# Small attention on a block-diagonal context tile, with the mask added by a matmul and the product on GpSimd

## The chip, the cores and the metric

The kernel runs on one NeuronCore of a Trainium2 chip. The metric is the device time of one execution in microseconds. In the profile PE is TensorE's matmul, PEld its weight load, DVE is VectorE, ACT ScalarE, POOL GpSimd and SP the engine that issues most DMAs.

## What is computed

The network has four layers, each a cross attention to a context `ctx_512` (16 batches, 1500 rows of 64 numbers) and a feed-forward part, over an `x` of 16 batches, 56 rows and 256 numbers. The change is in the attention of the third layer, called L2. There the sequence has only 56 rows, the mask is causal, so only the first 56 rows of the context count:

```
qp = q @ Wq.T
kv = latent_kv @ Wkv_expand.T
k, v = jnp.split(kv, 2, axis=-1)
scores = jnp.einsum('bhqd,bhkd->bhqk', qh, kh) * inv_sqrt_d
causal = jnp.tril(jnp.ones((sq, sk), dtype=bool))
scores = jnp.where(causal, scores, jnp.finfo(scores.dtype).min)
attn = jax.nn.softmax(scores, axis=-1)
out = jnp.einsum('bhqk,bhkd->bhqd', attn, vh)
return out @ Wout.T
```

There are 16 heads of 16 numbers, and everything is in 32 bit floats.

## The kernel before

`network` (L2038) runs eight stages one after the other. Each stage is a block of five engine programs with hand-written waits on semaphores; where a block or a `cleanup_on_exit` ends, all engines meet at a barrier. So stages do not overlap, and inside one stage the order on each engine is the order in which its program is written.

The stage `small_attention` (L2069) has two parts. `project_small` (L1764) first loads four weights from SP's queue (`early`, L1778 to L1782) inside `layer_norm` (L233), then folds the query and key weights together and projects, so that `net.q2` (128 partitions, 16 batches, 448 columns) holds queries that can be multiplied with the context itself: partitions 0 to 63 belong to one half of the heads, 64 to 127 to the other, and the 448 columns are 8 heads by 56 queries. Its matmuls at L1799 (transposes of the output weight), L1804, L1811 and L1823 are quoted in the rows below.

`attend_small` (L1857) then works batch by batch. SP loads the batch's context block twice side by side into `lat` (L1908) and its queries into `q` (L1909), four buffers deep, waiting for the values of an older batch. For one batch the steps are:

- TensorE transposes the doubled context (L1916), ScalarE copies it to `latT` (L2001).
- TensorE makes the scores with 8 matmuls (L1935): 64 rows (one half of the partitions), 112 weight columns (two heads of 56 queries), 56 moving columns.
- VectorE adds the mask (`masked`, L1968), takes the maximum of each row (`peak`, L1977) and subtracts it (`gap`, L1983); ScalarE makes the exponential (`e`, L2011); VectorE sums it (`total`, L1965), takes the reciprocal (`inv`, L1974) and multiplies (`prob`, L1980).
- TensorE transposes the probabilities of a head pair at a time, 8 transposes of 112 rows by 56 columns (L1927); ScalarE copies them (`probT`, L2007).
- TensorE multiplies with the values, 2 matmuls of 56 rows, 64 weight columns and 448 moving columns, each to its own half of the output partitions (L1944); ScalarE copies the result to `net.cT` (L2014).

TensorE's order within one step (L1922 on) is: transposes of batch b-2, scores of b, values of b-2, context transpose of b+1:

```
for n in range(NB2):
    a, m = n // 4, n % 4
    last = nc.tensor.transpose(ps_t[0:S, a, m * QB2:(m + 1) * QB2], prob[:, w % 2, n, :], net.ident[0:QB2, 0:QB2])
...
for a in (0, 1):
    for n in range(NB2 // 2):
        last = nc.tensor.matmul(ps_s[0:QB2, u % 2, a, n * S:(n + 1) * S], q[a * DC:(a + 1) * DC, u, n * QB2:(n + 1) * QB2],
                                latT[a * DC:(a + 1) * DC, u % 2, :], start=True, stop=True)
```

VectorE interleaves the front of batch b (mask, peak, gap) with the back of batch b-1 (total, reciprocal, product). GpSimd has nothing to do in the stage. After it, `add_attention` (L1064) multiplies `net.cT` with the output weights (L1105).

Lines of other stages that the rows below quote: L415 is a matmul of the first layer's query projection, L1524 the product of the expert layers on GpSimd, L123 a product of the rotation of the context on GpSimd, L1050 a memset on GpSimd in the large attention, L994 the last operation of the large attention.

Of the kernel before, what the change touches and what calls it, by code (L numbers as in the profile page):

```python
# [7 lines left out]
F32 = mybir.dt.float32  # L8
F32R = mybir.dt.float32r
U32 = mybir.dt.uint32  # L10
ALU = mybir.AluOpType
# [3 lines left out]
P = 128  # L15
# [217 lines left out]
def layer_norm(net, tag, early, fold_pe=None, fold_act=None, fold_dve=None):  # L233
# [3 lines left out]
    with nc.cleanup_on_exit(), ExitStack() as ctx:  # L237
# [17 lines left out]
        @block.sync  # L255
        def _(sp):
            early(sp)

# [1505 lines left out]
def project_small(net):  # L1764
# [3 lines left out]
    with nc.cleanup_on_exit(), ExitStack() as ctx:  # L1768
# [9 lines left out]
        def early(sp):  # L1778
# [3 lines left out]
            sp.dma_start(wo[:], net.inp["L2_xattn_Wout"].rearrange("(z p) d -> p z d", p=P)).then_inc(w_in, 16)  # L1782

        layer_norm(net, "L2n", early)
# [72 lines left out]
def attend_small(net):  # L1857
# [3 lines left out]
    with nc.cleanup_on_exit(), ExitStack() as ctx:  # L1861
        sb, ps, sem = phase_tools(net, ctx, "L2a")
        NB = 4
        q = sb("q", [P, NB, CH])
        lat = sb("lat", [S, NB, 2, DC])
        latT = sb("latT", [P, 2, S])
        mask = sb("mask", [QB2, S])
        masked, gap = sb("masked", [QB2, 2, NB2, S]), sb("gap", [QB2, 2, NB2, S])
        peak, e = sb("peak", [QB2, 2, NB2]), sb("e", [QB2, 2, NB2, S])
        total, inv, prob = sb("total", [QB2, 2, NB2]), sb("inv", [QB2, 2, NB2]), sb("prob", [QB2, 2, NB2, S])  # L1870
        probT = sb("probT", [S, 2, NQ])
        ps_l, ps_s = ps("ps_l", [P, 512]), ps("ps_s", [P, 2, 2, 512])
        ps_t, ps_v = ps("ps_t", [P, 2, 512]), ps("ps_v", [P, 512])
        mask_in, loaded = sem("mask_in"), [sem(f"loaded{u}") for u in range(NB)]
        waited, l_mm, l_out = sem("waited"), sem("l_mm"), sem("l_out")
        s_mm = sem("s_mm")
        masked_done = sem("masked_done")
        peak_done, total_done, inv_done = sem("peak_done"), sem("total_done"), sem("inv_done")
        gap_done = sem("gap_done")
        exp_done = sem("exp_done")  # L1880
        prob_done = sem("prob_done")
        t_mm = sem("t_mm")
        t_out = sem("t_out")
        v_mm = sem("v_mm")
        v_out = sem("v_out")
        block = ctx.enter_context(nc.Block())

        def over_batches(eng, step):


            step(0, 0, 0, True, False)
            step(1, 1, 0, True, False)
            with eng.Fori(0, (B - NB) // NB) as it:
                for u in range(NB):
                    step(NB * it + u + 2, (u + 2) % NB, it + (u + 2) // NB, True, True)
# [228 lines left out]
```

## Time and profile before

| | |
|---|---|
| time, median of 3 runs | 2601.43 us (2601.0 to 2603.98) |
| time of the profiled execution | 2592.42 us |
| its span | 2590.7 us |
| mean granted TensorE clock | 0.921 |
| PE busy | 2385.9 us (92%) |
| PEld busy | 1701.5 us (66%) |
| DVE busy | 1554.0 us (60%) |
| ACT busy | 1081.5 us (42%) |
| POOL busy | 1275.4 us (49%) |

The busy shares are averages over stages that do not overlap. The granted clock is given as a share of 2.4 GHz; it takes two levels, 0.50 (1.2 GHz) and 1.00, and a stretch that shows a value between them held both. A matmul's record runs from its issue to its modelled end, and records overlap, so the price of a matmul in a row of them is the distance from start to start. A matmul of 32 bit floats appears as two records, a transpose as one.

### The profile page before, as it was taken

Reading aid. Unit: us, or ns where it says so; the run is one execution under the profiler, and the core shown is the slowest. Engines: PE = TensorE matmul, PEld = TensorE weight load, DVE = VectorE, ACT = ScalarE, POOL = GpSimd, SP = SyncE. Lnnn points to the kernel's source line nnn. Section 1 sums busy time; section 2 is a strip of 40 time slices with the busy share of each in tenths; the row PEclk is TensorE's granted clock in tenths of the full one; section 3 lists DMA queues with packets and bytes.
Section 4 is the critical chain, followed back from the end, with each engine's and each line's share of the span. In section 5 each row is a group of like instructions: output and inputs, shape, how many; then the busy total and the mean of one; then the engine's idle time right before and its main releaser. Section 6 shows DMA issues by size and latency. Waiting matters only on the chain. (4 is left out here: it accounts for less than half of the span.)

```text
span 2590.7 us, 35542 instructions
## 1 busy us (share of the span) xinstructions
PE 2385.9 (92%) x12167; PEld 1701.5 (66%) x12167; DVE 1554.0 (60%) x1790; ACT 1081.5 (42%) x2118; POOL 1275.4 (49%) x729
## 2 busy tenths in 40 slices
PE   7899999985999989899999978896898999999878
PEld 5666666655999956566666656566665666666568
DVE  3578888844444467666767644443576676767334
ACT  3455565542444422144545521223321454545345
POOL 0078878850333335377777720001254577777413
PEclk9899999987999999799999987567998899999979
DMA  4222222202344412223232100102221322222023
GB/s 124 66 66 67 68 58 67 65 3 57 95 116 118 121 54 60 49 56 76 62 76 62 43 7 11 47 19 77 82 68 24 72 71 68 70 69 57 1 84 110
DMA packets 142054, 166.14 MB, mean 64 GB/s; under 512 B 69242, under 2 KB 114452, under 8 KB 141924
## 3 DMA queue, kind: packets, MB, share of 16 engines
q1 hardware_dynamic: 141924, 164.45, 25.1%
q8 instruction: 76, 1.25, 0.2%
q14 instruction: 54, 0.44, 0.1%
HBM read 130.06 MB, written 19.66 MB: 58 GB/s over the span
## 5 line engine op out<-in xcount | busy, mean ns | idle before, releaser
L983 DVE TENSOR_REDUCE L_neg_max<-L_ps_max 128x1 fp32r<-128x1500 f32 x327 | 561.5, 1717 | 304.8 <-PE L_ps_max L817 302.7
L1058 POOL TENSOR_TENSOR L_total<-L_total,L_prob 125x896 f32<-125x896 f32 x288 | 621.9, 2159 | 40.8 <-POOL L_total L1058 0.4
L941 ACT ACTIVATE L_prob<-L_ps_s 125x448 f32<-125x448 f32 x864 | 400.7, 563 | 316.4 <-PE L_ps_s L851 316.2
L849 PE MATMUL L_ps_s<-L_q,L_k_all 128*125 128x448 f32 x864 | 319.1, 369 | 0.0
L1058 POOL TENSOR_TENSOR L_total<-L_prob 125x896 f32<-125x896 f32 x48 | 109.5, 2281 | 287.0 <-ACT L_prob L941 287.0
L817 PE MATMUL L_ps_max<-L_k_all,L_q 128*128 128x500 f32 x747 | 230.1, 417 | 12.2 <-DVE L_neg_max L983 8.2
L851 PE MATMUL L_ps_s<-net_h_high,L_k_low 65*125 65x448 f32 x624 | 229.2, 367 | 0.0
L1058 POOL TENSOR_TENSOR L_total<-L_total,net_hT 125x896 f32<-125x896 f32 x96 | 209.2, 2179 | 13.4 <-POOL L_total L1058 0.5
L817 PEld LDWEIGHTS L_ps_max<-L_k_all,L_q 128*128 128x128 f32 x747 | 135.2, 194 | 107.1 <-issue 77.0
L851 PE MATMUL L_ps_s<-net_h_high,net_h_low 65*125 65x448 f32 x528 | 197.5, 374 | 0.0
L1524 POOL TENSOR_TENSOR L0f_hid<-L0f_prod,L0f_gate 128x448 f32<-128x448 f32 x72 | 89.3, 1246 | 208.9 <-DVE L0f_prod L1496 208.9
L941 ACT ACTIVATE net_hT<-L_ps_s 125x448 f32<-125x448 f32 x288 | 136.7, 564 | 96.7 <-PE L_ps_s L851 96.7
L849 PEld LDWEIGHTS L_ps_s<-L_q,L_k_all 128*125 128x125 f32 x864 | 163.2, 189 | 20.6 <-issue 2.1
L989 DVE RECIPROCAL L_tot<-L_tot 128x448 f32<-128x448 f32 x48 | 141.2, 2942 | 25.3 <-ACT L_tot L948 25.3
L851 PEld LDWEIGHTS L_ps_s<-net_h_high,L_k_low 65*125 65x125 f32 x624 | 117.0, 187 | 13.1
L1204 POOL MEMSET L2r_one_rows<- 2x896 f32 x1 | 0.8, 834 | 253.0 <-POOLq L1068 253.0
L860 PE MATMUL L_ps_v<-L_prob,rope_kv 125*64 125x448 f32 x576 | 118.8, 547 | 0.0
L1416 PE MATMUL L0f_ps_h<-net_h_high,L0f_high 128*128 128x448 f32 x288 | 106.6, 370 | 4.3 <-DVE L0f_low L1487 4.3
L851 PEld LDWEIGHTS L_ps_s<-net_h_high,net_h_low 65*125 65x125 f32 x528 | 101.7, 193 | 11.8
L1416 PE MATMUL L0f_ps_h<-net_h_low,L0f_high 128*128 128x448 f32 x288 | 106.6, 370 | 0.0
L1416 PE MATMUL L0f_ps_h<-net_h_high,L0f_low 128*128 128x448 f32 x288 | 106.2, 369 | 0.0
L860 PE MATMUL L_ps_v<-L_prob,L_kv 125*64 125x448 f32 x512 | 106.1, 545 | 0.0
(437 smaller groups left out, 4878.8 us busy)
## 6 DMA issues: line engine op xcount, KB each, us to landing
L0f_gate<-gates SPq DMA_DIRECT2D x72, 224.0 KB
L_k_all<-kv_high SPq DMA_DIRECT2D x40, 375.0 KB
net_h_high<-L_q SPq DMA_DIRECT2D x48, 224.0 KB, 2.8
L3f_gate<-gates SPq DMA_DIRECT2D x16, 448.0 KB
net_cT<-in_L_xattn_Wq SPq DMA_DIRECT2D x24, 256.0 KB, 2.9
net_cT<-in_L_xattn_Wo SPq DMA_DIRECT2D x48, 128.0 KB, 2.3
rope_raw<-in_ctx SPq DMA_DIRECT2D x16, 375.0 KB
kv_rows<-rope_kv SPq DMA_DIRECT2D x16, 375.0 KB
```

Of the source, the lines that this page charges most:

```text
L817: last = nc.tensor.matmul((ps_s if apart else ps_max)[:, c, 0:MC], net.q[:, b, j * P:(j + 1) * P], k_all[b % 3][:, c * MC:(c + 1) * MC], s ...
L849: nc.tensor.matmul(ps_s[0:KP, (n - 1) % 4, 0:CH], k_all[b % 3][:, t * KP:(t + 1) * KP], net.q[:, b, c * CH:(c + 1) * CH], start=True, stop ...
L851: nc.tensor.matmul(ps_s[0:KP, (n - 1) % 4, 0:CH], k_low[b % NL][:, t * KP:(t + 1) * KP], q_max[b % 2][:, c * CH:(c + 1) * CH], start=False ...
L860: last = nc.tensor.matmul(ps_v[c * DC:(c + 1) * DC, 0:CH], kv[b % NV][:, t, :], prob[(TL * b + t) % NP][:, c * CH:(c + 1) * CH], start=(t ...
L941: nc.scalar.activation(prob[(TL * b + t) % NP][:, c * CH:(c + 1) * CH], ps_s[0:KP, (halves(b, t, c) - 1) % 4, 0:CH], ACT.Exp).then_inc(exp ...
L983: nc.vector.tensor_reduce(neg_max[b % 2][:, j:j + 1], three, AX.XY, ALU.max, negate=True).then_inc(max_done, 1)
L989: nc.vector.reciprocal(tot[:], tot[:]).then_inc(inv_done, 1)
L1058: nc.gpsimd.tensor_tensor(total[b % 2][:], prob[TL * b % NP] if t == 1 else total[b % 2][:], prob[(TL * b + t) % NP], ALU.add).then_inc(po ...
L1204: nc.gpsimd.memset(one_rows[:], 1.0).then_inc(ones_set, 1)
L1416: last = nc.tensor.matmul(ps_h[:, NU * c + n, 0:CH], w1_of(w)[:, u, n, k, :], h[:, k, c * CH:(c + 1) * CH], start=(k == 0 and j == 0), sto ...
L1524: nc.gpsimd.tensor_tensor(hid[:, c], prod[:, c] if up else act_out[:, c], gate[:, u, c * CH:(c + 1) * CH], ALU.mult).then_inc(hid_done, 1)
```

## The change

The context is put once into a tile `net.lat` of 112 partitions, 16 batches and 128 columns: rows 0 to 55 hold it in columns 0 to 63, rows 56 to 111 in columns 64 to 127, and the rest is zero. GpSimd writes the zeros and SP loads all batches with two DMAs, both inside the layer norm of `project_small`. With that tile the scores of a batch are 4 matmuls of 128 rows, 112 weight columns and 112 moving columns, the probabilities are turned by 4 transposes of 112 by 112, and the values are one matmul of 112 rows, 128 weight columns and 448 moving columns. The mask is widened once to 448 columns and is written into PSUM by a single-pass matmul with the identity, onto which the scores accumulate. The product with the reciprocal goes from VectorE to GpSimd. `net.q2` is read directly, the loops over batches are written out, transposes lag by 3 batches and values by 4. The semaphores of the new loads are cleaned up at the end of `small_attention` by an outer `cleanup_on_exit`.

```diff
+            sp.wait_ge(net.lat_zero, 1)
+            for a in (0, 1):
+                sp.dma_start(net.lat[a * S:(a + 1) * S, :, a * DC:(a + 1) * DC],
+                             net.inp["ctx_512"][:, 0:S, :].rearrange("b s d -> s b d")).then_inc(net.lat_in, 16)
+
+        def zero_latents(pool):
+            nc.gpsimd.memset(net.lat[:], 0.0).then_inc(net.lat_zero, 1)
+
+        layer_norm(net, "L2n", early, pool_work=zero_latents)
...
         @block.sync
         def _(sp):
             sp.dma_start(mask[:], net.inp["causal"]).then_inc(mask_in, 16)
-            with sp.Fori(0, B // NB) as it:
-                for u in range(NB):
-                    b = NB * it + u
-
-                    sp.wait_ge(v_mm, b + 1)
-                    for a in (0, 1):
-                        sp.dma_start(lat[:, u, a, :], net.inp["ctx_512"][b, 0:S, :]).then_inc(loaded[u], 16)
-                    sp.dma_start(q[:, u, :], net.q2[:, b, :]).then_inc(loaded[u], 16)
...
+            def turn_context(b):
+                if b >= 2:
+                    pe.wait_ge(l_out, b - 1)
+                nc.tensor.transpose(ps_l[:, b % 2, 0:W], net.lat[:, b, :], net.ident[0:W, 0:W]).then_inc(l_mm, 1)
+
+            def scores(b):
+                if b >= 2:
+                    pe.wait_ge(gap_done, b - 1)
+                nc.tensor.matmul(ps_s[0:W, b % 2, 0:CH], net.ident_r[0:W, 0:W], mask_r[:].rearrange("p n a s -> p (n a s)"),
+                                 start=True, stop=False, skip_group_check=True)
+                pe.wait_ge(l_out, b + 1)
+                for n in range(NG):
+                    last = nc.tensor.matmul(ps_s[0:W, b % 2, n * W:(n + 1) * W], net.q2[:, b, n * W:(n + 1) * W], latT[b % 2][:],
+                                            start=False, stop=True, skip_group_check=True)
+                last.then_inc(s_mm, 1)
+
+            def turn_probs(b):
+                pe.wait_ge(prob_done, b + 1)
+                if b >= 2:
+                    pe.wait_ge(t_out, b - 1)
+                for n in range(NG):
+                    last = nc.tensor.transpose(ps_t[0:W, b % 2, n * W:(n + 1) * W], prob[b % 3][:, n * W:(n + 1) * W], net.ident[0:W, 0:W])
+                last.then_inc(t_mm, 1)
+
+            def values(b):
+                pe.wait_ge(t_out, b + 1)
+                if b >= 2:
+                    pe.wait_ge(v_out, b - 1)
+                nc.tensor.matmul(ps_v[:, b % 2, 0:CH], net.lat[:, b, :], probT[b % 2][:], start=True, stop=True).then_inc(v_mm, 1)
+
+            pe.wait_ge(net.lat_in, 32)
+            turn_context(0)
+            pe.wait_ge(mask_done, 1)
+            for b in range(B + VLAG):
+                if b < B:
+                    scores(b)
+                if b + 1 < B:
+                    turn_context(b + 1)
+                if 0 <= b - TLAG < B:
+                    turn_probs(b - TLAG)
+                if b >= VLAG:
+                    values(b - VLAG)
...
+            dve.wait_ge(mask_in, 16)
+            nc.vector.tensor_copy(mask_r[:].rearrange("p n a s -> p (n a) s"), mask[:].unsqueeze(1).to_broadcast([W, 2 * NG, S])).then_inc(mask_done, 1)
+            for b in range(B + 1):
+                if b < B:
                     dve.wait_ge(s_mm, b + 1)
+                    nc.vector.tensor_reduce(peak[:, b % 2], groups(ps_s[0:W, b % 2, 0:CH]), AX.X, ALU.max).then_inc(peak_done, 1)
                     dve.wait_ge(peak_done, b + 1)
+                    if b >= 2:
+                        dve.wait_ge(exp_done, b - 1)
+                    nc.vector.tensor_tensor(groups(gap[b % 2][:]), groups(ps_s[0:W, b % 2, 0:CH]), wide(peak[:, b % 2]),
+                                            ALU.subtract).then_inc(gap_done, 1)
+                if b:
+                    v = b - 1
+                    dve.wait_ge(exp_done, v + 1)
+                    nc.vector.tensor_reduce(total[:, v % 2], groups(e[v % 3][:]), AX.X, ALU.add).then_inc(total_done, 1)
+                    dve.wait_ge(total_done, v + 1)
+                    if v >= 2:
+                        dve.wait_ge(prob_done, v - 1)
+                    nc.vector.reciprocal(inv[:, v % 2], total[:, v % 2]).then_inc(inv_done, 1)
+
+        @block.gpsimd
+        def _(pool):
+            for b in range(B):
+                pool.wait_ge(inv_done, b + 1)
+                if b >= 3:
+                    pool.wait_ge(t_mm, b - 2)
+                nc.gpsimd.tensor_tensor(groups(prob[b % 3][:]), groups(e[b % 3][:]), wide(inv[:, b % 2]), ALU.mult).then_inc(prob_done, 1)
...
+            for b in range(B + VLAG):
+                if b + 1 < B:
+                    turn_context(b + 1)
+                if b < B:
+                    act.wait_ge(gap_done, b + 1)
+                    if b >= 3:
+                        act.wait_ge(prob_done, b - 2)
+                    nc.scalar.activation(e[b % 3][:], gap[b % 2][:], ACT.Exp).then_inc(exp_done, 1)
...
+                    nc.scalar.activation(probT[v % 2][:], ps_t[0:W, v % 2, 0:CH], ACT.Copy).then_inc(t_out, 1)
...
+                    nc.scalar.activation(net.cT[:, :, v * S:(v + 1) * S], groups(ps_v[:, v % 2, 0:CH]), ACT.Copy).then_inc(v_out, 1)
...
         def small_attention():
             with ExitStack() as own:
+                own.enter_context(nc.cleanup_on_exit())
                 net.q2 = own.enter_context(nc.sbuf_tensor("L2_q2", [P, B, CH], F32))
+                net.lat = own.enter_context(nc.sbuf_tensor("L2_lat", [2 * S, B, 2 * DC], F32))
```

## Rows read from the trace of the kernel before

**Rows 1.** Timeline, start of the small attention: start us, duration us, engine, line, operation.

```profile
1620.21 0.33 SPq L1901 DMA_DIRECT2D L2a_mask<-in_causal  x1
...
1621.82 0.54 SPq L1909 DMA_DIRECT2D L2a_q<-L_q  x1
...
1624.24 0.32 PE L1916 MATMUL L2a_ps_l<-net_ident,L2a_lat 56*128 56x56 f32 x1 [5.42 <-DMA L2a_q<-L_q]
```

**Rows 2.** Timeline, the exits of the large and of the small attention.

```profile
575.50 0.63 DVE L994 TENSOR_TENSOR net_cT<-L_raw,L_tot 128x448 f32<-128x448 f32 x1
...
577.48 2.90 PE L1105 MATMUL L0o_ps_o<-net_m,net_cT 128*128 128x256 f32 x6 [5.58 <-PEq L2061]
...
1727.74 0.54 ACT L2014 ACTIVATE net_cT<-L2a_ps_v 128x448 f32<-128x448 f32 x1 [1.94 <-PE L2a_ps_v L1944]
...
1729.10 9.43 PE L1105 MATMUL L2o_ps_o<-net_m,net_cT 128*128 128x256 f32 x32 [1.40 <-PEq L1861]
```

**Rows 3.** Windows: stretch, us, busy of each engine, granted clock, DMA share, GB/s.

```profile
1636.00:1714.00 78.00, 77.63 (x366) 50.48 (x365) 38.26 (x78) 25.01 (x51) 0.00 (x0) 0.50 0.12 40
```

**Rows 4.** Timeline of TensorE's matmuls, one batch of the small attention.

```profile
1640.31 2.53 PE L1935 MATMUL L2a_ps_s<-L2a_latT,L2a_q 64*112 64x56 f32 x16
...
1642.77 1.76 PE L1944 MATMUL L2a_ps_v<-L2a_probT,L2a_lat 56*64 56x448 f32 x4
...
1644.46 0.35 PE L1916 MATMUL L2a_ps_l<-net_ident,L2a_lat 56*128 56x56 f32 x1
...
1644.84 1.67 PE L1927 MATMUL L2a_ps_t<-net_ident,L2a_prob 112*56 112x112 f32 x8
...
1646.43 2.53 PE L1935 MATMUL L2a_ps_s<-L2a_latT,L2a_q 64*112 64x56 f32 x16
```

**Rows 5.** Groups by form, 1560 to 1720 us: busy us, mean ns, then idle before.

```profile
L1977 DVE TENSOR_REDUCE L2a_peak<-L2a_masked 112x8 f32<-112x448 f32 x16 | 9.9, 620 | 0.0
...
L1980 DVE TENSOR_TENSOR L2a_prob<-L2a_e,L2a_inv 112x448 f32<-112x448 f32 x15 | 9.2, 616 | 0.0
L2011 ACT ACTIVATE L2a_e<-L2a_gap 112x448 f32<-112x448 f32 x15 | 8.5, 564 | 0.5 <-DVE L2a_gap L1983 0.5
...
L2014 ACT ACTIVATE net_cT<-L2a_ps_v 128x448 f32 x12 | 6.5, 543 | 34.5 <-PE L2a_ps_v L1944 34.5
...
L1974 DVE RECIPROCAL L2a_inv<-L2a_total 112x8 f32<-112x8 f32 x15 | 2.9, 193 | 0.0
```

**Rows 6.** Timeline of TensorE at the upper clock, first layer's projection and this layer's.

```profile
49.01 1.97 PE L415 MATMUL L0p_ps_a<-L0p_c_sb,L0p_bt_sb 96*128 96x64 f32 x16
...
1602.39 0.36 PE L1823 MATMUL L2p_ps_a<-net_h_low,L2p_a_high 128*128 128x448 f32 x1
...
1602.60 0.37 PE L1823 MATMUL L2p_ps_a<-net_h_high,L2p_a_low 128*128 128x448 f32 x1
```

**Rows 7.** Groups by form, GpSimd, whole span.

```profile
L1524 POOL TENSOR_TENSOR L0f_hid<-L0f_prod,L0f_gate 128x448 f32<-128x448 f32 x72 | 89.3, 1246 | 208.9 <-DVE L0f_prod L1496 208.9
...
L123 POOL TENSOR_TENSOR rope_turned<-rope_raw,rope_sin 125x384 f32<-125x384 f32 x16 | 20.6, 1287 | 80.8 <-DMA rope_raw<-in_ctx 55.0 <-POOLq L237 25.8
...
L1050 POOL MEMSET L_k_low<- 1x1500 f32 x4 | 5.3, 1341 | 0.0
```

**Rows 8.** Timeline of TensorE, the projection of the small attention.

```profile
1583.40 3.48 PE L1799 MATMUL L2p_ps_t<-net_ident,L2p_wo 128*16 128x128 f32 x16
...
1586.80 3.98 PE L1804 MATMUL L2p_ps_a<-L2p_wk,L2p_wq 16*128 16x64 f32 x32
...
1590.71 7.09 PE L1811 MATMUL L2p_ps_t<-L2p_woT,L2p_wv 16*64 16x256 f32 x32
```

**Rows 9.** Windows of one microsecond in the same stretch, columns as in rows 3.

```profile
1584.00:1585.00 1.00, 1.00 (x7) 0.62 (x6) 0.87 (x2) 0.59 (x2) 0.00 (x0) 0.50 0.00 0
...
1587.00:1588.00 1.00, 1.00 (x10) 1.00 (x11) 1.00 (x1) 0.00 (x0) 0.00 (x0) 1.00 0.00 0
...
1591.00:1592.00 1.00, 1.00 (x6) 0.47 (x5) 0.55 (x1) 0.91 (x2) 0.00 (x0) 0.50 0.00 0
```

More of the change, by code:

```diff
@@ L230, in load_first, with layer_norm @@
         self.load(sp, 1, 1)
-def layer_norm(net, tag, early, fold_pe=None, fold_act=None, fold_dve=None):
+def layer_norm(net, tag, early, fold_pe=None, fold_act=None, fold_dve=None, pool_work=None):
     nc = net.nc
@@ L257, in _ @@
             early(sp)
+        @block.gpsimd
+        def _(pool):
+            if pool_work:
+                pool_work(pool)
         @block.vector
@@ L1862, in attend_small @@
         sb, ps, sem = phase_tools(net, ctx, "L2a")
[L1863 to L1885, printed above, removed]
-        block = ctx.enter_context(nc.Block())
[L1888 to L1893, printed above, removed]
-                for u in range(NB):
-                    step(NB * it + u + 2, (u + 2) % NB, it + (u + 2) // NB, True, True)
-            for b in range(B - NB + 2, B + 2):
-                step(b, b % NB, b // NB, b < B, True)
+        NG, W = H // 4, 2 * S
@@ new lines, in attend_small @@
+        TLAG, VLAG = 3, 4
+        latT = [sb(f"latT{i}", [P, W]) for i in (0, 1)]
+        mask, mask_r = sb("mask", [W, S]), sb("mask_r", [W, NG, 2, S], F32R)
+        gap = [sb(f"gap{i}", [W, CH]) for i in (0, 1)]
+        e, prob = [sb(f"e{i}", [W, CH]) for i in range(3)], [sb(f"prob{i}", [W, CH]) for i in range(3)]
+        peak, total, inv = sb("peak", [W, 2, H // 2]), sb("total", [W, 2, H // 2]), sb("inv", [W, 2, H // 2])
+        probT = [sb(f"probT{i}", [W, CH]) for i in (0, 1)]
+        ps_l, ps_s, ps_t, ps_v = (ps(n, [P, 2, 512]) for n in ("ps_l", "ps_s", "ps_t", "ps_v"))
@@ new lines, in attend_small, with groups @@
+        mask_in, mask_done = sem("mask_in"), sem("mask_done")
+        l_mm, l_out, s_mm, t_mm, t_out, v_mm, v_out = (sem(n) for n in ("l_mm", "l_out", "s_mm", "t_mm", "t_out", "v_mm", "v_out"))
+        peak_done, gap_done, exp_done, total_done, inv_done, prob_done = (
+            sem(n) for n in ("peak_done", "gap_done", "exp_done", "total_done", "inv_done", "prob_done"))
+        block = ctx.enter_context(nc.Block())
+        def groups(ap):
+            return ap.rearrange("p (n s) -> p n s", s=S)
@@ L1899, in _, with wide @@
+        def wide(ap):
+            return ap.unsqueeze(2).to_broadcast([W, H // 2, S])
         @block.sync
```

103 lines of the change are left out of this document (14 added, 89 removed).

## The prediction

> **What bounds the kernel now.** The small attention is a stage of its own between two barriers, so I first read its start and its end in the timeline. Its first instruction is the mask's DMA at 1620.21 us [rows 1], its last the copy that ends at 1728.28, and TensorE's first matmul of the next stage starts at 1729.10, after waiting for the barrier at the stage's exit [rows 2]. That is 108.9 us in which no other stage runs; what the stage loses, the end of the program moves by.
>
> Next, the windows view of the steady part: in the 78 us from 1636 to 1714 TensorE is busy 77.63 us at a granted clock of 0.50, VectorE 38.26, ScalarE 25.01, GpSimd nothing [rows 3]. So TensorE sets the pace, at its lower level of 1.2 GHz although it never rests. The timeline of TensorE alone shows one batch: scores at 1640.31, again at 1646.43, a period of 6.12 us [rows 4]. Its pieces, from start to start: scores 2.46 (16 records, two for each of 8 matmuls), values 1.69 (4 records), context transpose 0.38, probability transposes 1.59 (8 records). One VectorE pass over 112x448 takes 0.62 us, ScalarE's about 0.55 [rows 5].
>
> **The change, part by part.** Prices at the lower clock come from these pieces. A transpose with 112 moving columns takes 1.59/8 = 0.20 us, about two cycles for a column, so 448 such columns take some 0.75 us.
>
> Scores: 4 matmuls of 128 rows by 112 weights with 112 moving columns, so 8 records. Bounds: 0.154 us (2.46/16, today's narrower record) to 0.20; I take 0.19, since the moving columns are those of the transpose: 1.5 us. Values: one matmul, two records of 448 columns. Today four such records fit in 1.69 us, because two run beside each other on separate column halves; so the bounds are 0.85 and 1.5, and I take 1.5, as nothing is left to run beside. Four probability transposes instead of eight: 0.8; the context transpose, now 112 columns: 0.2. The mask's matmul is single-pass: L1823 needs 0.21 us for 448 columns at the upper clock [rows 6], 0.38 at the lower. With five hand-overs of 0.04 the period at the lower clock is **4.6 us**.
>
> At the upper clock everything halves except where weights limit it: L415, with 128 weight columns and only 64 moving ones, needs 1.97/16 = 0.123 us a record [rows 6], so 112 columns need about 0.11. Scores 0.88, five transposes 0.55, values 0.76, mask 0.21, hand-overs 0.2: **2.6 us** (2.4 to 2.9).
>
> VectorE loses the mask's addition and the product and keeps peak, gap and total at 0.62 plus about 0.03 each, and the reciprocal at 0.2: 2.2 us a batch. ScalarE keeps three passes of some 0.55 and the small copy: under 2.0. Both stay under 2.6 and hide behind TensorE, except while TensorE has no transposes or values to do: in the first four batches VectorE paces, 2.2 us each.
>
> The product on GpSimd is 112x448 with one broadcast operand. Nothing like it ran there before; the nearest row, L1524 at 128x448, has 1.25 us; L123's 1.287 for 384 elements would give 1.50, the upper bound [rows 7]; I take 1.2. GpSimd's queue is empty in this stage, and the product has from the reciprocal of a batch to its transposes three batches later, so under 2.6 us it costs nothing but its own length in the tail. (GPSIMD Engine Reference of the Trainium skill, Engine selection, would leave this product on VectorE, since a two-input elementwise operation takes about twice as long on GpSimd. The rows agree on the price, 1.25 against 0.62 us. By the rule's advice VectorE would carry 2.8 us a batch and set the pace, some 2.5 us more over the twelve batches.)
>
> The loads: per batch the two latent loads and q's DMA go, and with them SP's waits. The latents now load once, from the layer norm's SP queue behind four weight loads and a wait for GpSimd's memset. At L1050's 1.341 us for 1500 columns [rows 7] the 2048 columns take 1.8 us; behind the wait are only the two loads themselves. They must land by 1620; the norm's SP queue runs at 1565, so 50 us of projection cover them. If they did not land in time, TensorE would start late by just that.
>
> Start: mask issue at 1620.21, its landing, the widening copy of 0.62, then scores. Today q is issued at 1621.82 and lets TensorE go at 1624.24, 2.4 us later [rows 1]; less the queue's own part, mask plus copy make the first scores start about 2.8 us after the stage's start. Tail after the last scores: peak and gap 1.3, exponential 0.56, total and reciprocal 0.85, product 1.2, transposes 0.67 with the pipeline's end, copy 0.55, values 0.97, copy 0.55, hand-overs 0.45: 7.1 (8.2 at the lower clock). Exit: 0.82 us today; the added outer cleanup is what the large attention already has, where the last operation ends at 576.13 and the next stage's TensorE starts at 577.48 [rows 2]: 1.35, so 0.5 more.
>
> **The sum**, at the upper clock from the fifth batch on: 2.8 + 4 x 2.2 + 12 x 2.6 + 7.1 + 1.35 = 51.2 us in place of 108.9, a gain of 57.7. The profiled execution took 2592.42 us (span 2590.7), the median of the runs is 2601.43, 9 us above; I take the gain off the median: **2544 us**. The output projection behind the stage starts at the lower clock today (L1105: 32 records in 9.43 us, 0.295 each [rows 2], where 256 columns at the upper level would need 0.21); if the stage hands over a raised clock, up to 2.6 us more are gained.
>
> **The clock, on which it hangs.** Three stretches of a TensorE that never rests [rows 8, 9]: transposes with all 128 rows (L1799) run at 0.50 at 1584, and by 1587 the clock reads 1.00; then L1804, of 16 rows and 64 moving columns, runs, and by 1591 it reads 0.50; L1811, 16 rows on two column halves, stays there. In today's attention scores and values use 64 and 56 rows. So in these stretches 1.00 came after unbroken work on all 128 rows, and 0.50 went with unbroken work on some of them. In the new kernel every matmul has 112 or 128 rows, and at the lower clock TensorE would be the pace and hardly rest. That is why I expect the clock to rise. (The page TensorE: Matmul & The Clock Gate of the Trainium skill, Part 4, says a transpose does not count as busy for the raised clock; by that rule a fifth of the new period would speak against a rise, which is the first rival below. L1799's stretch, nothing but transposes before 1.00, disagrees with it.)
>
> **Rivals.**
> 1. The clock stays at 0.50, because a fifth of the period (1.0 of 4.6 us) is transposes and the early batches leave gaps. For: this stage has read 0.50 all through; against: L1799. 2.8 + 8.8 + 12 x 4.6 + 8.2 + 1.35 = 76.4: gain 32.5, 2569 us. Chance 0.12.
> 2. It alternates: once raised, weight loads fill more of each score record (0.11 against 0.09 of streaming), as with L1804, whose clock fell again [rows 8, 9]. Against: those are 16 rows, these 128. Equal shares make 2/(1/2.6 + 1/4.6) = 3.3 us a batch: gain 49, 2552 us. Chance 0.15.
> 3. Slower than before: GpSimd's product becomes the pace. It decides above the period at which the stage is as long as now, (108.9 - 2.8 - 7.1 - 1.35)/16 = 6.1 us, that is 13.6 ns an element, where L1524 shows 2.8 and L123 3.4 [rows 7]. At 7 us, with a tail longer by the same 5.8: 2.8 + 16 x 7 + 12.9 + 1.35 = 129, 20 us slower, 2621. Only an unknown cost of the broadcast operand speaks for it. Chance 0.02.
> 4. The change does not do what it says at the start: the latents land after 1620, so that TensorE waits as it does for q now. 5 us late would make 2549. For: the runs of 256 bytes; against: 50 us of cover. Chance 0.05.
>
> **How the numbers follow.** The forecast, raised clock from about the fifth batch, has 0.66. Its own bounds: a period of 2.4 to 2.9 (-2.4 to +3.6 over twelve batches), the next stage's clock (-2.6), GpSimd at 1.5 (+0.3), a rise two batches later (+4): 2539 to 2552. The range takes in the alternating and the late-load case with their own scatter, **2536 to 2562**, and leaves out rivals 1 and 3, 0.14 of the chance, and some edges. About 0.2%, 5 us, is what a measurement of this kernel can tell from no change. All cases but the third are faster by more than that: faster 0.97, same 0.01, slower 0.02.
>
> **What would show it.** Right: the windows view reads 1.00 from some 8 us after the stage's start, scores follow each other at about 2.6 us, TensorE is over 85% busy there, VectorE's peak waits for the scores and not the reverse, and the next stage's first matmul comes some 51 us after the mask's DMA. Wrong: a clock of 0.50 with a period near 4.6; TensorE waiting for the product or for the probabilities' copy; scores longer than 0.9 us at clock 1.00; a first scores matmul that waits for the latents' DMA. The GpSimd product over 2.6 us would break the sum by itself.

## The result and the profile after

The changed kernel takes 2535.73 us (median of 4 runs, 2528.56 to 2542.12) where the kernel before takes 2601.22 in the same session (4 runs, 2592.69 to 2603.98): a ratio of 0.9758, with a 95% interval of 0.9735 to 0.978. The forecast was 2544, with a range of 2536 to 2562.

| profiled execution | before | after | difference |
|---|---|---|---|
| time, us | 2592.42 | 2528.56 | -63.9 |
| span, us | 2590.7 | 2526.8 | -63.9 |
| up to the mask's DMA | 1620.21 | 1620.87 | +0.7 |
| stage (mask's DMA to the next stage's first matmul) | 108.89 | 45.87 | -63.0 |
| from there to the end | 861.6 | 860.06 | -1.5 |

So the time went where the change was made, and the stage that follows gained a little. Start and end of the stage in the timeline of after (start, duration, engine, line, operation); they answer to [rows 1] and [rows 2]:

```profile
1620.87 0.33 SPq L1898 DMA_DIRECT2D L2a_mask<-in_causal  x1
...
1620.92 0.29 PE L1905 MATMUL L2a_ps_l<-net_ident,L_lat 112*128 112x112 f32 x1 [1.44 <-PEq L1773]
...
1622.62 0.39 DVE L1948 CAST L2a_mask_r<-L2a_mask 112x448 fp32r<-112x448 f32 x1 [2.48 <-DMA L2a_mask<-in_causal]
...
1623.07 0.72 PE L1910 MATMUL L2a_ps_s<-L2a_mask_r,net_ident_r 112*112 112x448 f32 x1 [1.86 <-DVE L2a_mask_r L1948]
...
1664.99 0.54 ACT L2001 ACTIVATE net_cT<-L2a_ps_v 128x448 f32<-128x448 f32 x1 [0.39 <-PE L2a_ps_v L1930]
...
1666.74 7.14 PE L1110 MATMUL L2o_ps_o<-net_m,net_cT 128*128 128x256 f32 x32 [1.78 <-PEq L2049]
```

TensorE waits only for the mask: the context's transpose is done at 1621.2, the mask lands and is widened by 1623.0. The latents' DMAs were issued at 1567.95, long before. At the other end the next stage's 32 records take 7.14 us in place of 9.43.

The windows view, two microseconds each and then the steady part, answers to [rows 3] (busy time of TensorE, its weight loads, VectorE, ScalarE and GpSimd, then the granted clock, DMA share, GB/s):

```profile
1616.00:1620.00 4.00, 3.48 (x18) 2.86 (x16) 2.20 (x4) 0.00 (x0) 0.00 (x0) 1.00 0.00 0
1620.00:1622.00 2.00, 0.29 (x1) 0.14 (x1) 0.14 (x1) 0.27 (x1) 0.00 (x0) 0.90 0.06 9
1622.00:1624.00 2.00, 0.93 (x4) 0.87 (x5) 0.39 (x1) 0.00 (x0) 0.00 (x0) 0.50 0.02 4
1624.00:1626.00 2.00, 2.00 (x10) 1.57 (x10) 0.65 (x2) 0.48 (x2) 0.00 (x0) 0.50 0.00 0
1626.00:1628.00 2.00, 2.00 (x10) 1.76 (x10) 0.91 (x2) 1.77 (x3) 0.00 (x0) 0.50 0.00 0
1628.00:1630.00 2.00, 1.84 (x13) 1.36 (x13) 1.93 (x5) 0.87 (x3) 0.18 (x1) 0.89 0.00 0
...
1636.00:1658.00 22.00, 22.00 (x159) 17.88 (x157) 19.59 (x40) 15.32 (x40) 8.92 (x10) 1.00 0.00 1
```

The projection hands over 1.00; the wait for the mask loses it; after unbroken work on 112 and 128 rows it is back at about 1628, 7 us into the stage, and stays. TensorE is busy 22.00 of 22.00 us and VectorE 19.59: the pace is still TensorE's, but VectorE is busy for 89% of it.

One batch in the timeline of TensorE, answering to [rows 4]:

```profile
1650.62 0.95 PE L1914 MATMUL L2a_ps_s<-L2a_latT,L_q 128*112 128x112 f32 x8
...
1651.41 0.26 PE L1905 MATMUL L2a_ps_l<-net_ident,L_lat 112*128 112x112 f32 x1
...
1651.51 0.54 PE L1923 MATMUL L2a_ps_t<-net_ident,L2a_prob 112*112 112x112 f32 x4
...
1651.89 0.93 PE L1930 MATMUL L2a_ps_v<-L2a_probT,L_lat 112*128 112x448 f32 x2
...
1652.31 0.71 PE L1910 MATMUL L2a_ps_s<-L2a_mask_r,net_ident_r 112*112 112x448 f32 x1
...
1652.86 0.56 PE L1914 MATMUL L2a_ps_s<-L2a_latT,L_q 128*112 128x112 f32 x4
```

Scores to scores is 2.24 us, against 6.12. From start to start: scores 0.79, context transpose 0.10, probability transposes 0.38, values and mask together 0.97 (the mask's record is issued while the values still stream). Groups of the stage for VectorE and GpSimd, answering to [rows 5] and [rows 7] (busy us, mean ns, idle before):

```profile
L1973 POOL TENSOR_TENSOR L2a_prob<-L2a_e,L2a_inv 112x448 f32<-112x448 f32 x16 | 14.9, 936 | 79.4 <-DVE L2a_inv L1965 79.4
L1794 POOL MEMSET L_lat<- 112x2048 f32 x1 | 1.8, 1809 | 56.9 <-POOLq L1561 56.9
...
L1956 DVE TENSOR_TENSOR L2a_gap<-L2a_ps_s,L2a_peak 112x448 f32<-112x448 f32 x16 | 10.0, 625 | 0.6
L1952 DVE TENSOR_REDUCE L2a_peak<-L2a_ps_s 112x8 f32<-112x448 f32 x16 | 9.8, 615 | 5.8 <-PE L2a_ps_s L1914 5.8
L1961 DVE TENSOR_REDUCE L2a_total<-L2a_e 112x8 f32<-112x448 f32 x16 | 9.7, 607 | 0.0
```

VectorE's peak waits for TensorE's scores (5.8 us in the stage) and not the reverse, as the forecast asked; GpSimd waits for VectorE's reciprocal.

### The profile page after: what moved, and what is told of

The parts are those of the page before. It is cut to its first block and busy times, and to the rows that moved or that the text cites. A ratio compares the mean times of both kernels' runs of the same rounds, so it can differ in the third digit from the quotient of the medians.

```text
span 2526.8 us, 34893 instructions
## 1 busy us (share of the span) xinstructions
PE 2326.3 (92%) x11959; PEld 1666.0 (66%) x11959; DVE 1537.9 (61%) x1759; ACT 1075.5 (43%) x2118; POOL 1291.7 (51%) x746
## 5 line engine op out<-in xcount | busy, mean ns | idle before, releaser
L629 DVE TENSOR_TENSOR L1p_prod<-L1p_ps_big,L1p_tab 96x448 f32<-96x448 f32 x128 | 72.9, 614 | 40.4 <-PE L1p_ps_big L524 38.7
```

The source lines that it names most:

```text
L629: last = nc.vector.tensor_tensor(prod[:, u % 2, n, :], ps_big[0:AQ, z, 0:CH], tab[:, table, :], ALU.mult)
```

## Experiments

"Stage" below is measured as in the table, from the profile of each run. The kernel before was timed beside every group of runs (medians 2593.4 to 2599.0); ratios are to it. All but one start from the changed kernel (stage 45.9, period 2.24). In the whole time only the run on half rows, the run with the shortest lag and the run on the kernel before stand clear of the changed kernel (0.9735 to 0.978); one run was timed once, and the intervals of the others overlap. What is said of those rests on the stage of one profiled execution each. The clock rises there some 4 us (mask loaded ahead) to 13 us (mask back on VectorE) after the stage's start, so differences of a microsecond or two are read inside the stage and not from its length.

### Does the clock rise because the rows are full?

```diff
-                    ... net.q2[:, b, n * W:(n + 1) * W], latT[b % 2][:],
+                    ... net.q2[0:DC, b, n * W:(n + 1) * W], latT[b % 2][0:DC, :],
...
-                nc.tensor.matmul(ps_v[:, b % 2, 0:CH], net.lat[:, b, :], probT[b % 2][:], start=True, stop=True)
+                nc.tensor.matmul(ps_v[:, b % 2, 0:CH], net.lat[0:S, b, :], probT[b % 2][0:S, :], start=True, stop=True)
```

> Scores use only partitions 0 to 63 and values only 0 to 55, so half of the heads are left out of the scores and of the output; the number of matmuls, their weight columns and their moving columns stay as in the changed kernel. My theory: it is the rows in use that let the clock rise, so scores and values on half of the rows bring the clock back to 0.50 for most of the stage; the period is then that of the same columns at the lower clock, 4.3 to 4.6 us, and the stage some 69 us instead of 45.9. The difference between 6.12 and that period is what fewer TensorE passes are worth, the rest down to 2.24 is the clock. Rival: dense streaming is enough, whatever the rows: clock 1.00, period 2.24, stage 45.9 us.

Measured: 2579.57 us (3 runs), ratio 0.9915 (0.9885 to 0.9944); stage 88.1 us. Windows and one batch of TensorE:

```profile
1640.00:1710.00 70.00, 70.00 (x215) 42.04 (x216) 27.50 (x57) 24.65 (x54) 13.99 (x15) 0.50 0.00 1
...
1726.00:1732.00 6.00, 6.00 (x31) 5.25 (x30) 2.88 (x9) 0.84 (x3) 0.00 (x0) 1.00 0.00 0
```

```profile
1664.32 1.83 PE L1914 MATMUL L2a_ps_s<-L2a_latT,L_q 64*112 64x112 f32 x8
1666.09 0.45 PE L1905 MATMUL L2a_ps_l<-net_ident,L_lat 112*128 112x112 f32 x1
1666.33 0.95 PE L1923 MATMUL L2a_ps_t<-net_ident,L2a_prob 112*112 112x112 f32 x4
1667.21 1.85 PE L1930 MATMUL L2a_ps_v<-L2a_probT,L_lat 56*128 56x448 f32 x2
...
1669.64 0.71 PE L1914 MATMUL L2a_ps_s<-L2a_latT,L_q 64*112 64x112 f32 x2
```

The instructions, their number and their moving columns are those of the changed kernel, and TensorE is busy 70.00 of 70.00 us; only the rows of two of them are halved, and from 1640 to 1710 the clock reads 0.50. It reads 1.00 again in the next stage, on 128 rows. This is the direct evidence for the rows. It does not tell the rows apart from two things that change with them: the part of the array in use is halved too, and the row count now changes from piece to piece. The mask's record, on 112 rows as before, is followed by the scores after 0.64 us (1663.68 to 1664.32) where the changed kernel at the same clock took 0.51 (1623.07 to 1623.58). L1804 in [rows 8, 9], 16 rows throughout, has no such changes, and its clock fell too. The size was missed (69 expected): the period is 5.32 us, more than twice 2.24. At the same clock the first batches of the changed kernel need 1.50 us for eight score records (1623.58 to 1625.08), here it is 1.77. Why records on half the rows take longer at the same clock was not settled, so the split that was expected from this run (6.12 to its period for the fewer passes, the rest for the clock) cannot be read from it.

### What is each part worth in the new pace?

**The product back on VectorE.**

```diff
                     nc.vector.reciprocal(inv[:, v % 2], total[:, v % 2]).then_inc(inv_done, 1)
-
-        @block.gpsimd
...
+                    dve.wait_ge(inv_done, v + 1)
+                    if v >= 3:
+                        dve.wait_ge(t_mm, v - 2)
+                    nc.vector.tensor_tensor(groups(prob[v % 3][:]), groups(e[v % 3][:]), wide(inv[:, v % 2]), ALU.mult).then_inc(prob_done, 1)
```

> The product goes back from GpSimd to VectorE, behind the reciprocal; all else as in the changed kernel. My theory: TensorE sets the pace there at 2.24 us a batch with VectorE close behind at about 2.2, so VectorE with 0.65 us more becomes the pace at about 2.85 us. The stage from the mask's DMA to the next stage's first matmul grows from 45.9 to about 54.5 us (15 x 0.6 more, 0.3 less in the tail), if the clock stays at 1.00 with TensorE some 80% busy; the time is about 9 us above the changed kernel, some 2544. Rival: the product's engine does not matter, since TensorE sets the pace: stage 45.9 us, no difference. Second rival: the clock falls as TensorE rests, and the period goes to 3.5 or more, stage over 65 us.

Measured: 2539.14 us (4 runs), ratio 0.9767 (0.9738 to 0.9796); stage 52.6 us. VectorE's peaks in the timeline, and the windows view:

```profile
1648.76 0.62 DVE L1952 TENSOR_REDUCE L2a_peak<-L2a_ps_s 112x8 f32<-112x448 f32 x1
...
1651.38 0.62 DVE L1952 TENSOR_REDUCE L2a_peak<-L2a_ps_s 112x8 f32<-112x448 f32 x1
```

```profile
1640.00:1644.00 4.00, 4.00 (x17) 3.09 (x18) 3.28 (x7) 1.77 (x5) 0.00 (x0) 0.57 0.00 0
...
1648.00:1664.00 16.00, 15.36 (x102) 11.50 (x100) 15.35 (x32) 9.89 (x26) 0.00 (x0) 1.00 0.00 2
```

From 1646 on the peak no longer waits for scores, VectorE has no pause of note, and the period is VectorE's 2.62 (2.85 was expected). The part is worth 6.7 us of stage. Some 0.7 us of that come by the clock, the second rival for a short while: after a pause of 1.38 us for the probabilities' copy (up to 1639.96) it reads 0.50 for some 3.4 us, and VectorE's peak, otherwise every 2.62 us, comes once after 3.31 (1640.21 to 1643.52).

**The mask back on VectorE** (no mask matmul, no widening; one more pass into a tile `masked`, from which peak and gap are taken):

```diff
-                nc.tensor.matmul(ps_s[0:W, b % 2, 0:CH], net.ident_r[0:W, 0:W], mask_r[:].rearrange("p n a s -> p (n a s)"),
-                                 start=True, stop=False, skip_group_check=True)
...
+                    nc.vector.tensor_tensor(groups(masked[b % 2][:]), groups(ps_s[0:W, b % 2, 0:CH]),
+                                            mask[:].unsqueeze(1).to_broadcast([W, H // 2, S]), ALU.add).then_inc(mask_done, 1)
```

> The mask goes back from TensorE to VectorE: no mask matmul and no widening copy; VectorE adds the mask to the scores (one more pass over 112x448 per batch) before peak and gap. My theory (TensorE at 1.00 with 2.24 us a batch and VectorE just under it, so any VectorE pass put back becomes the pace, as the product put back made 2.61): period 2.6 to 2.75 us, VectorE without rest, stage 52 to 55 us in place of 45.9, total 6 to 9 us above the changed kernel. Rival (TensorE alone sets the pace, the mask's matmul of 0.20 us is its price): period 2.04, stage about 43 us.

Measured: 2537.15 us (4 runs), ratio 0.9773 (0.9745 to 0.9801); stage 49.1 us, period 2.57 (scores at 1642.67, 1645.24, 1647.81), VectorE busy 23.02 of 24 us. The pace is VectorE's, as expected, and not the 2.04 of the rival. But the stage is 3 us shorter than my lower end. Some 2 us of that is the start: the first scores start 0.69 us after the stage's start, in the changed kernel 2.71 (1623.58), since without the mask's matmul in front they do not wait for the mask. That pointed to the two last experiments.

**The values as two matmuls on column halves**, as the kernel before had them (but with all 112 rows):

```diff
-                nc.tensor.matmul(ps_v[:, b % 2, 0:CH], net.lat[:, b, :], probT[b % 2][:], start=True, stop=True).then_inc(v_mm, 1)
+                for a in (0, 1):
+                    last = nc.tensor.matmul(ps_v[a * DC:(a + 1) * DC, b % 2, 0:CH], net.lat[:, b, a * DC:(a + 1) * DC], probT[b % 2][:],
+                                            start=True, stop=True)
+                last.then_inc(v_mm, 1)
```

> The values go back to two matmuls on separate column halves of the array, each with all 112 rows, 64 weight columns and 448 moving columns. My theory: the two run beside each other as before and take the same 0.76 us at the upper clock, and as all rows are in use the clock stays at 1.00: period 2.2 to 2.35, stage 45.9 within 1.5 us. Rival: column halves count against the clock: 0.50 and a period over 4 us, stage near 69. Second rival: they do not overlap, values take 1.5 us, period 3.0, stage about 57.

Measured: one run, 2541.85 us; stage 49.5 us, period 2.56, clock 1.00. One batch of TensorE:

```profile
1643.67 0.97 PE L1931 MATMUL L2a_ps_v<-L2a_probT,L_lat 112*64 112x448 f32 x4
1644.58 0.46 PE L1910 MATMUL L2a_ps_s<-L2a_mask_r,net_ident_r 112*112 112x448 f32 x1
1644.88 0.95 PE L1914 MATMUL L2a_ps_s<-L2a_latT,L_q 128*112 128x112 f32 x8
```

The four records overlap in pairs (0.91 us from the first to the mask's record, where four of 0.38 in a row would take 1.5) and do not lower the clock. But the expected 45.9 was missed: values and mask together take 1.21 us in place of 0.97 and the transposes ahead of them 0.47 in place of 0.38: 0.32 us a batch more than with one matmul on the full array. Why was not tested.

### How much lag does the chain need?

**One batch for the transposes and two for the values**, in place of three and four:

```diff
-        TLAG, VLAG = 3, 4
+        TLAG, VLAG = 1, 2
```

> Transposes one batch behind the scores instead of three, values two instead of four; same instructions otherwise. My theory: TensorE then waits in every batch for the chain of the batch before: from the end of the scores peak and gap 1.3, total and reciprocal 0.85, product 0.95, with hand-overs 3.2 us, and only then transposes 0.4, values 0.76, mask and scores 1.0: period about 5.5 us at the upper clock, 7.4 at the lower, which TensorE at 40% busy is likely to get; stage 95 to 125 us, so most or all of the gain is lost. Rival: the order hardly matters since the total of TensorE's work is the same: stage within 3 us of 45.9.

Measured: 2605.5 us (8 runs), ratio 1.0022 (1.0003 to 1.004); stage 116.3 us. Its group of probability transposes, and the window of the stage's middle:

```profile
L1923 PE MATMUL L2a_ps_t<-net_ident,L2a_prob 112*112 112x112 f32 x58 | 12.8, 363 | 45.2 <-POOL L2a_prob L1973 45.2
```

```profile
1640.00:1700.00 60.00, 35.29 (x137) 25.98 (x138) 15.81 (x32) 15.95 (x33) 8.15 (x9) 0.67 0.00 0
```

TensorE waits 45.2 us for the product, works little over half of the time, and loses the raised clock too. With this lag all that the other parts bring is gone: the longer lag is no slack to spare but a condition.

**Two and three:**

```diff
-        TLAG, VLAG = 3, 4
+        TLAG, VLAG = 2, 3
```

> Transposes follow their scores by two batches and values by three (changed kernel: three and four; an earlier run had one and two). My theory (the chain peak, gap, next batch's place on VectorE, total, reciprocal, product ends some 3.3 us after the scores of the next batch, and with a lag of two TensorE asks for it one period plus 0.1 us after them): period 3.2 us at the raised clock, TensorE waits about 0.9 us a batch for the product, stage 62 us (59 to 72, the upper end if the clock falls for part of it), total about 16 us above the changed kernel. Rival (two batches are lag enough, only a lag of one starves TensorE): period 2.24 to 2.4, stage 45 to 48.

Measured: 2543.8 us (4 runs), ratio 0.9783 (0.9758 to 0.9807); stage 52.9 us, between theory and rival. The timeline of one loop:

```profile
1653.54 0.26 PE L1905 MATMUL L2a_ps_l<-net_ident,L_lat 112*128 112x112 f32 x1
...
1655.87 0.94 POOL L1973 TENSOR_TENSOR L2a_prob<-L2a_e,L2a_inv 112x448 f32<-112x448 f32 x1 [1.52 <-DVE L2a_inv L1965]
...
1656.60 0.26 PE L1905 MATMUL L2a_ps_l<-net_ident,L_lat 112*128 112x112 f32 x1
...
1656.86 0.60 PE L1923 MATMUL L2a_ps_t<-net_ident,L2a_prob 112*112 112x112 f32 x4
...
1659.05 0.26 PE L1905 MATMUL L2a_ps_l<-net_ident,L_lat 112*128 112x112 f32 x1
...
1659.92 0.59 PE L1923 MATMUL L2a_ps_t<-net_ident,L2a_prob 112*112 112x112 f32 x4 [0.61 <-POOL L2a_prob L1973]
```

The chain's length was right: scores that end at 1653.54, where the context transpose follows them, release, by the order on VectorE, the product of the batch before, which ends at 1656.81, 3.27 us later. What I had wrong is the loop. From that product the way leads on over transposes, values and the next scores, which end at 1659.05, 2.24 us later. This loop of 5.5 us goes round once in two batches at this lag, so the period is 2.75 (measured: 5.50 us from the scores at 1652.76 to those at 1658.26). With a lag of one the same loop allows no less than 5.5, and the run above, partly at the lower clock, has 6.7 to 7.5. With a lag of three it allows 5.5 / 3 = 1.8, below TensorE's own 2.24. The loop was read off after the run; the next run, whose expectation did not have it yet, agrees with it.

**The product made twice on GpSimd**, the first time into a spare tile, tests the cover that a lag of three leaves, 3 x 2.24 - 5.5 = 1.2 us:

```diff
+        spare = [sb(f"spare{i}", [W, CH]) for i in range(3)]
...
+                nc.gpsimd.tensor_tensor(groups(spare[b % 3][:]), groups(e[b % 3][:]), wide(inv[:, b % 2]), ALU.mult)
                 nc.gpsimd.tensor_tensor(groups(prob[b % 3][:]), groups(e[b % 3][:]), wide(inv[:, b % 2]), ALU.mult).then_inc(prob_done, 1)
```

> GpSimd makes the product twice, the first time into a spare tile: 1.88 us a batch in place of 0.94, nothing else changes. My theory (the product is hidden by the lag of three batches, its length counts only in the tail): period stays 2.24 to 2.30, stage about 47 us (46.5 to 49), that is 0.95 us in the tail and perhaps some at the start. By my count a batch's product ends some 4.2 us after the scores of the batch behind it, and TensorE asks for it 4.6 us after them, so 0.3 to 0.4 us of cover are left. Rival (GpSimd's product is on the path, or it slows VectorE when both work): period 2.6 or more, stage 52 us or more.

Measured: 2536.45 us (4 runs), ratio 0.9762 (0.9739 to 0.9785); stage 47.3 us, period 2.24 (scores at 1646.29, 1648.52, 1650.76), TensorE busy 19.00 of 19 us. The second 0.94 us is hidden in every batch; the stage is 1.4 us longer, all of it after the last scores have started (10.82 us to the next stage, in place of 9.40). GpSimd is not the pace, and would not be at twice its price.

### The same part in the kernel before

The product to GpSimd alone, in the kernel before:

```diff
-                if back is not None:
-                    dve.wait_ge(inv_done, b)
-                    nc.vector.tensor_tensor(prob[:, back], e[:, back], bc(inv[:, back]), ALU.mult).then_inc(prob_done, 1)
...
+        @block.gpsimd
+        def _(pool):
+            for b in range(B):
+                pool.wait_ge(inv_done, b + 1)
+                nc.gpsimd.tensor_tensor(prob[:, b % 2], e[:, b % 2], bc(inv[:, b % 2]), ALU.mult).then_inc(prob_done, 1)
```

> The kernel before with one part of the change alone: the product with the reciprocal goes from VectorE to GpSimd, nothing else. My theory (before, TensorE at 1.2 GHz sets the pace and VectorE has more than half of its time free): the period stays about 6.1 us (6.0 to 6.3), the stage 108 to 110 us, the total within 3 us of the kernel before, though the same part is worth 6.7 us of stage in the changed kernel, where the pace is 2.24. Rival (the part has a value of its own, whatever the pace): stage 102 us.

Measured: 2596.9 us (12 runs), ratio 1.0002 (0.999 to 1.0014); stage 108.6 us, period 6.07. Worth nothing there, 6.7 us of stage in the changed kernel. The reading of [rows 3], TensorE alone sets the pace, held.

### A version that starts earlier

**The mask loaded in the layer norm and widened at the start of VectorE's part of the projection:**

```diff
+            sp.dma_start(net.mask[:], net.inp["causal"]).then_inc(net.mask_in, 16)
             sp.wait_ge(net.lat_zero, 1)
...
+            dve.wait_ge(net.mask_in, 16)
+            nc.vector.tensor_copy(net.mask_r[:].rearrange("p n a s -> p (n a) s"), net.mask[:].unsqueeze(1).to_broadcast([2 * S, 2 * (H // 4), S])).then_inc(net.mask_done, 1)
             for k in range(KT):
                 dve.wait_ge(t_mm, k + 1)
...
```

> The mask is loaded in the layer norm before the stage and widened there, at the start of VectorE's part of the projection, so that at the stage's start only the context's transpose and its copy stand ahead of the first scores. My theory (mask DMA, landing and widening copy are the whole of the 2.2 us start): first scores 0.6 to 0.8 us after the stage's start, stage about 44.4 us (43.5 to 44.9) in place of 45.9, total 1.0 to 2.5 us below the changed kernel, which this measurement can hardly tell from it; the stage's length can. The first stretch's clock is 0.50 still. Rival (the start is the exit barrier and the queues' own start-up, whichever instruction is first): stage 45.5 to 46.

Measured: 2531.2 us (4 runs), ratio 0.9739 (0.9714 to 0.9764). From the first context transpose (1624.51) to the next stage's first matmul (1668.15) it is 43.64 us, in the changed kernel 45.82 (1620.92 to 1666.74, the mask's DMA being 0.05 earlier). The first scores come 0.64 us after that transpose. TensorE pauses 1.44 us at the barrier as before, but no longer the 1.86 for the mask; yet the clock falls once more:

```profile
1624.00:1626.00 2.00, 1.34 (x7) 1.09 (x8) 0.00 (x0) 0.26 (x1) 0.00 (x0) 0.85 0.00 0
1626.00:1628.00 2.00, 2.00 (x10) 1.57 (x9) 1.15 (x2) 0.98 (x2) 0.00 (x0) 0.50 0.00 0
1628.00:1630.00 2.00, 1.85 (x14) 1.57 (x13) 0.97 (x3) 1.41 (x3) 0.00 (x0) 0.79 0.00 0
1630.00:1632.00 2.00, 1.70 (x16) 1.41 (x15) 1.93 (x5) 0.73 (x2) 0.78 (x1) 1.00 0.00 0
```

**And on ScalarE the probabilities' copy ahead of the exponential:**

```diff
-                if b < B:
-                    act.wait_ge(gap_done, b + 1)
...
-                    nc.scalar.activation(e[b % 3][:], gap[b % 2][:], ACT.Exp).then_inc(exp_done, 1)
                 v = b - TLAG
...
                     nc.scalar.activation(probT[v % 2][:], ps_t[0:W, v % 2, 0:CH], ACT.Copy).then_inc(t_out, 1)
+                if b < B:
+                    act.wait_ge(gap_done, b + 1)
...
+                    nc.scalar.activation(e[b % 3][:], gap[b % 2][:], ACT.Exp).then_inc(exp_done, 1)
```

> The mask loaded and widened ahead as in the run before, and on ScalarE the copy of the turned probabilities now stands ahead of the exponential of the newer batch. My theory (between the fifth and the sixth scores TensorE waits for the first such copy, which stands behind an exponential that waits for VectorE; that pause is 3.25 us from scores to scores in place of 2.24): the pause shrinks by 0.5 to 0.8 us, the later period stays 2.24, stage from the first context transpose to the next stage's matmul 42.9 us (42.6 to 43.4) in place of 43.6 with the mask alone and 45.8 in the changed kernel. Total about 3 us below the changed kernel. Rival (the copy in front delays the exponential and so VectorE): period 2.3 or more, stage 44 or more.

Measured: 2529.28 us (5 runs, 2525.01 to 2534.84), ratio 0.9745 (0.9726 to 0.9765); 42.56 us from the first context transpose (1626.91) to the next stage (1669.47). From the fifth to the sixth scores it is 2.42 us (1635.34 to 1637.76) in place of 3.25, and the later period stays 2.24. Together the two edits take 3.3 us off the stage; in the whole time their interval overlaps that of the changed kernel, so this measurement cannot tell the two apart.

## Why the prediction held, and where its sizes were off

**Bound and pace.** That TensorE at 1.2 GHz set the stage's length was right, and the product moved alone shows it. That full rows let the clock rise was the step on which all hung; the trace of after has it at 1.00 from 7 us into the stage (8 forecast), and the run on half rows, as busy and never raised from 1640 to 1710, shows that it hangs on the rows, with the limits named there. Rival 1 and rival 2 did not come: the clock neither stayed down nor alternated, with 0.48 of the 2.24 us spent on transposes. (TensorE: Matmul & The Clock Gate of the Trainium skill, Part 4, says that transposes do not count as busy for the raised clock in the way that matmuls do; here they did not keep it down.)

**The sum.** Stage 51.2 forecast, 45.87 measured:

| term | forecast | measured | rows |
|---|---|---|---|
| start | 2.8 | 2.20 | 1620.87 to 1623.07 |
| first four batches | 8.8 | 8.11 | to 1631.18, the fifth mask matmul |
| twelve batches | 31.2 | 26.94 | to 1658.12, where the last scores hand over |
| tail | 7.1 | 7.41 | to 1665.53, the end of the last copy |
| exit | 1.35 | 1.21 | to 1666.74 |

The step that failed is the period at the upper clock, "2.6 us (2.4 to 2.9)": it is 2.24, below its own bound. The third line was 4.26 us too long. Ten whole periods (1634.41 to 1656.79) make 3.6 of that. Another 1.3 is a slip of the sum: it counts a whole period for the last batch as well, whose transposes and values stand in the tail, and what is left of that batch takes 1.33 us (1656.79 to 1658.12).

The period was too dear in three pieces. The five hand-overs of 0.04 are none: TensorE has the next piece's weights loaded and goes on, 22.00 of 22.00 us. Scores, 0.88, took 0.79, 0.099 a record, and transposes, 0.55, took 0.48. Both prices came from L415 at 0.123 [rows 6], and that figure is the length of a group of 16 records and not the distance from start to start. The next matmul in the trace of before is

```profile
50.82 0.61 PE L366 MATMUL L0p_ps_wo<-net_ident,net_cT 128*128 128x128 f32 x4
```

so L415 needs 50.82 - 49.01 = 1.81 us, 0.113 a record with 128 weight columns, and 112 of the 128 make 0.099, as measured.

Against this stands one long step of 3.23 us from the fifth batch to the sixth (1631.18 to 1634.41), 0.6 us more than a forecast period: ScalarE's first copy of probabilities stands behind an exponential that waits for VectorE, as the last experiment shows by taking 0.8 us of it away. VectorE, priced at 2.2, is busy 1.99 of the 2.24 us (19.59 of 22.00), so it stays behind TensorE, though barely.

**The first four batches** came near their 8.8 us by luck. The forecast had VectorE as their pace, 2.2 us each. From 1624 to 1628 it is TensorE at the lower clock, busy 2.00 of every 2.00 us where VectorE is busy 0.65 and 0.91; VectorE is full, 1.93 of 2.00, only from 1628 on.

**The start** was 0.6 us shorter: the widening copy took 0.39 and not 0.62 us, and the mask had landed 1.75 us after its issue (1620.87 to 1622.62), where the forecast left some 2.2. **The next stage's clock**, named as up to 2.6 us and left out of the sum, gave 2.3 on the first 32 records and 1.5 by the end. With the 5.3 of the stage that is 6.8 of the 8.3 us between the forecast and the median; the rest lies in the scatter of the runs, by which the profiled executions are 9.0 and 7.2 us below their medians. The lower end of the range, 2536, was too high for the same two reasons: the median lies 0.3 us below it.

**The product** was priced at 1.2 and took 0.94. Rival 3 did not come, and the run with two products shows that 1.88 us a batch on GpSimd would not have been the pace either. The advice weighed in the prediction, to leave the product on VectorE (GPSIMD Engine Reference of the Trainium skill, Engine selection), would have cost 6.7 us of stage; the price it gives, about twice VectorE's, is 0.94 against 0.62 here, 1.5 times.

**The loads** did not show: issued at 1567.95, hidden by the projection; rival 4 did not come. The tail and the exit were right within 0.3 us.

**What the prediction did not see** is how much the lag carries. It said that the product "from the reciprocal of a batch to its transposes three batches later" costs nothing; with a lag of one it costs the whole gain, with two 7 us. Nor is it free up to 2.6 us at the measured period: its 0.94 and the 1.2 us of cover make about 2.1, an estimate from the loop of 5.5 us and the period of 2.24; 1.88 was tried.

## What to carry to other kernels

If TensorE is busy without rest and the clock still reads 0.50, look at the rows its matmuls use: an operand put twice on the diagonal of a zeroed tile keeps nearly all rows at work, and here the clock doubled with it. Moving a pass to another engine was worth nothing where its old engine was far from the pace, so price each part in the pace that the whole change makes. For a software pipeline, add up the loop from one batch's result back to the same engine and divide by the lag: the period is at least the larger of that and of the busiest engine's own time.

## What the runs showed of the hardware that was not expected

**The product with a broadcast operand was cheaper on GpSimd than one of two full operands**: 0.936 us for 112x448 with one operand of 8 elements a row, where two full operands of 128x448 take 1.246 [rows 7], and 1.152 on the same line in the third layer. That the broadcast makes the difference was not tested by itself.

**VectorE slowed beside GpSimd, in one kernel only.** In the kernel before with the product on GpSimd, the gap (both operands in SBUF) takes 0.898 us in place of 0.619, while its peak, beside GpSimd too, does not change. Groups by form of the kernel before, then with the product on GpSimd, and the timeline of one batch:

```profile
L1983 DVE TENSOR_TENSOR L2a_gap<-L2a_masked,L2a_peak 112x448 f32<-112x448 f32 x16 | 9.9, 619 | 0.0
```

```profile
L1961 POOL TENSOR_TENSOR L2a_prob<-L2a_e,L2a_inv 112x448 f32<-112x448 f32 x16 | 15.0, 937 | 203.9 <-DVE L2a_inv L1980 203.9
...
L1986 DVE TENSOR_TENSOR L2a_gap<-L2a_masked,L2a_peak 112x448 f32<-112x448 f32 x16 | 14.4, 898 | 0.6
...
L1983 DVE TENSOR_REDUCE L2a_peak<-L2a_masked 112x8 f32<-112x448 f32 x16 | 9.9, 621 | 0.0
```

```profile
1657.82 0.62 DVE L1983 TENSOR_REDUCE L2a_peak<-L2a_masked 112x8 f32<-112x448 f32 x1
1657.98 0.94 POOL L1961 TENSOR_TENSOR L2a_prob<-L2a_e,L2a_inv 112x448 f32<-112x448 f32 x1 [5.12 <-DVE L2a_inv L1980]
...
1658.48 0.92 DVE L1986 TENSOR_TENSOR L2a_gap<-L2a_masked,L2a_peak 112x448 f32<-112x448 f32 x1
```

In the changed kernel the gap reads the scores from PSUM and stays at 0.625 us, even with GpSimd's two products beside it. (SBUF — State Buffer of the Trainium skill, "SBUF: two separate sides", has VectorE and GpSimd share a pair of ports, which a VectorE operation with two SBUF inputs needs; both observations agree, though that section of the Trainium skill has the later one blocked in full, and of the 0.44 us of overlap here, 1658.48 to 1658.92, only 0.30 were lost.) Two operands in SBUF are not enough for the loss. With the mask back on VectorE in the changed kernel the gap has them too, and keeps its price:

```profile
L1956 DVE TENSOR_TENSOR L2a_gap<-L2a_masked,L2a_peak 112x448 f32<-112x448 f32 x14 | 8.8, 625 | 0.5
```

There it starts when the product has ended (1644.14 + 0.94 and 1645.24). So whether the two met in time decided, and not only where the gap reads; where they met was not varied by itself.

**The clock fell behind a pause, not in it.** With the mask loaded ahead, TensorE pauses for 1.44 us up to 1624.51; the window from 1624 reads 0.85 and only the next one 0.50, though TensorE is busy 2.00 of its 2.00 us. A start without that pause was not tried, since the barrier between the stages makes it.
